# Bias rows added by full-height matmuls with a picking matrix, in a two-layer graph kernel

**Profiler page.** The page is one execution under the profiler, slowest core; times in us unless marked ns, Lnnn a source line. Parts: engine busy times, 40 slices in busy tenths (PEclk is TensorE's granted clock), DMA queues, the critical chain, the costliest instruction groups (busy, mean ns, idle before and its releaser), DMA issues. The chain is left out here.

```text
span 2775.7 us, 57517 instructions
## 1 busy us (share of the span) xinstructions
PE 2502.0 (90%) x21760; PEld 1953.2 (70%) x21760; DVE 1786.3 (64%) x3946; ACT 1420.3 (51%) x2776; POOL 792.0 (29%) x716
## 2 busy tenths in 40 slices
PE   4999889998899997998989989899898998989988
PEld 3668756687566875667756687567876678666776
DVE  5786448864588545885568745587556874568644
ACT  3774238742377324772257722576326762267522
POOL 1321243213431134211433114331153311533014
PEclk9999989999899998999989999899999999999999
DMA  7212131122411224121141211413114121231213
GB/s 244 86 49 92 58 107 58 41 92 60 113 55 44 84 62 125 42 89 54 46 125 55 98 42 36 137 43 113 47 30 124 55 100 54 57 99 53 92 56 80
DMA packets 185509, 214.87 MB, mean 77 GB/s; under 512 B 14026, under 2 KB 151763, under 8 KB 182867
## 3 DMA queue, kind: packets, MB, share of 16 engines
q1 hardware_dynamic: 185170, 210.45, 24.5%
HBM read 150.62 MB, written 31.46 MB: 66 GB/s over the span
## 5 line engine op out<-in xcount | busy, mean ns | idle before, releaser
L1144 DVE CUSTOM_DVE_ANT_0 psum<-psum,bias 128x1024 f32<-128x1024 f32 x512 | 629.4, 1231 | 278.3 <-PE psum L1231 268.1
L1240 PE MATMUL psum<-ident,prob 128*128 128x128 f32 x4096 | 571.7, 284 | 10.6 <-DVE pt L1166 10.4
L1060 ACT ACTIVATE prob<-psum,negmax 128x1024 f32<-128x1024 f32 x512 | 572.0, 1117 | 13.7 <-DVE negmax L1144 13.7
L1240 PEld LDWEIGHTS psum<-ident,prob 128*128 128x128 f32 x4096 | 453.0, 143 | 117.2 <-issue 115.7
L1071 ACT ACTIVATE pt<-psum 128x512 f32<-128x512 f32 x640 | 369.4, 597 | 200.8 <-PE psum L1240 200.8
L1231 PE MATMUL psum<-late_or_stacks 96*128 96x512 f32 x1024 | 377.5, 453 | 87.8 <-ACT prob L1060 45.0
L376 POOL TENSOR_SCALAR bias<-adj_i 128x1024 f32<-128x1024 int32 x65 | 245.7, 3779 | 736.6 <-DVE negmax L1144 555.0
L1253 PE MATMUL psum<-pt,vtok 128*32 128x128 f32 x8192 | 328.2, 279 | 3.2 <-DVE pt L1166 3.1
L433 ACT ACTIVATE tmp<-psum,cols 128x256 f32<-128x256 f32 (+1 forms) x388 | 199.4, 528 | 246.7 <-PE psum L453 123.3
L1253 PEld LDWEIGHTS psum<-pt,vtok 128*32 128x32 f32 x8192 | 193.2, 109 | 179.1 <-issue 173.2
L1166 DVE COPY pt<-psum 128x512 f32<-128x512 f32 x384 | 264.7, 689 | 13.8 <-PE psum L1240 13.8
(11 more groups left out here) (144 smaller groups left out, 4870.3 us busy)
## 6 DMA issues: line engine op xcount, KB each, us to landing
late_or_stacks<-late_weights SPq DMA_DIRECT2D x16, 2560.0 KB, 12.0
adj_i<-in_adj SPq DMA_DIRECT2D x65, 512.0 KB, 4.0
adj_i<-in_adj_t SPq DMA_DIRECT2D x64, 512.0 KB, 4.1
late_or_stacks<-qk_parts SPq DMA_DIRECT2D x216, 128.0 KB, 2.4
late_or_stacks<-q_parts SPq DMA_DIRECT2D x195, 128.0 KB, 2.6
q_parts<-qk_parts SPq DMA_DIRECT2D x34, 512.0 KB, 4.1
xin<-in_x SPq DMA_DIRECT2D x9, 1024.0 KB, 5.2
out_y<-x SPq DMA_DIRECT2D x64, 128.0 KB, 1.7
```

Source lines behind the costliest of these rows:

```text
L1060: act.activation(prob[:, s % 2, :], plan.room(("s", s)), ACT.Exp, bias=negmax[:, s:s + 1], scale=-1.0, accum_out=rowsum[:, s:s + 1]).then_ ...
L1144: dve.tensor_tensor_reduce(plan.room(("s", s)), plan.room(("s", s)), bias[:, t % 2, :], -1.0, BIG, ALU.add, ALU.min, negmax[:, s:s + 1]).t ...
L1240: ins = pe.transpose(plan.room(("t", s, i))[:, k * P:(k + 1) * P], prob[:, s % 2, (4 * i + k) * P:(4 * i + k + 1) * P], ident[:, :])
```

**Old kernel.**

| what | value |
|---|---|
| time, median of three runs | 2779.74 us |
| span of the profiled execution | 2775.7 us |
| TensorE matmul (PE) busy | 2502.0 us, 90% |
| TensorE weight load (PEld) busy | 1953.2 us, 70% |
| VectorE (DVE) busy | 1786.3 us, 64% |
| ScalarE (ACT) busy | 1420.3 us, 51% |
| two-row bias matmuls: L508, L1273, L1296 (256 columns) | 72, 64, 64 |
| two-row bias matmuls: L815 (256 columns), L805 (512 columns) | 128, 64 |
| one two-row matmul of 256 columns, median | 379 to 381 ns |
| its weight load, median | 181 ns |

**Task.**

```python
# layer 0: attention with an edge bias, then an MLP
q = nx @ wq + bq; k = nx @ wk + bk; v = nx @ wv + bv     # 8 heads of 32
attn = softmax(q k^T / sqrt(32) + where(adj > 0, 0.1 * adj * adj, -inf))
x1 = x + (attn v @ wo + bo)
hid = x1 + gelu(ln(x1) @ w1 + b1) @ w2 + b2
# layer 1: aggregation by label, then a gated update
out = relu(agg @ Wd.T + bd)
r = sigmoid(out @ Wri.T + bri + hid @ Wrh.T + brh)       # z likewise
n = tanh(out @ Wni.T + bni + r * (hid @ Wnh.T + bnh))
y = layernorm((1 - z) * n + z * hid) * gamma + beta
```

**Change tried.** The matrix of ones, of which two rows were used, becomes `pick`, three matrices of 128 x 128, each zero but for the two rows of one third. The bias matmul now takes all 128 rows of `pick` and of `rows`, which is cleared at the start. Columns and counts stay as they were.

```diff
-        ones = sb("ones", [P, P], F32R)
+        pick = sb("pick", [P, 3, P], F32R)
...
-        row_rz, row_v = rows[0:2, 0:2 * D], rows[0:2, 2 * D:3 * D]
-        row_o, row_2 = rows[32:34, 0:D], rows[32:34, D:2 * D]
-        row_ni, row_nh = rows[64:66, 0:D], rows[64:66, D:2 * D]
+        pair_at = {"rz": (0, 0, 2 * D), "v": (0, 2 * D, D), "o": (1, 0, D), "2": (1, D, D), "ni": (2, 0, D), "nh": (2, D, D)}
...
+        def bias_rows(pe, dst, name):
+            third, at, n = pair_at[name]
+            pe.matmul(dst, pick[:, third, :], rows[:, at:at + n], start=True, stop=False)
...
-                pe.matmul(p.room(key)[:, 0:D], ones[0:2, :], row_v, start=True, stop=False)
+                bias_rows(pe, p.room(key)[:, 0:D], "v")
...
-                        pe.matmul(dst, ones[0:2, :], row_rz, start=True, stop=False)
+                        bias_rows(pe, dst, "rz")
...
-                            pe.matmul(dst, ones[64:66, :], row, start=True, stop=False)
+                            bias_rows(pe, dst, w)
...
+                sp.wait_ge(rows_clear, 1)
...
-                pool.memset(ones[:, :].bitcast(F32), 1.0)
+                pool.memset(rows[:, :].bitcast(F32), 0.0).then_inc(rows_clear, 1)
+                pool.memset(pick[:, :, :].bitcast(F32), 0.0).then_inc(w_ident, 1)
...
-                pool.wait_ge(w_ident, 2)
+                pool.wait_ge(w_ident, 3)
+                for third in range(3):
+                    pool.memset(pick[32 * third:32 * third + 2, third, :].bitcast(F32), 1.0).then_inc(w_ident, 1)
+                    pool.wait_ge(w_ident, 4 + third)
...
-                        pe.matmul(plan.room(key)[:, 0:D], ones[32:34, :], row_o, start=True, stop=False)
+                        bias_rows(pe, plan.room(key)[:, 0:D], "o")
...
-                        pe.matmul(plan.room(key)[:, 0:D], ones[32:34, :], row_2, start=True, stop=False)
+                        bias_rows(pe, plan.room(key)[:, 0:D], "2")
```

**Outcome.** Faster: a run takes 3.5% less time than it did.

The changed kernel took 2683.82 us (median of 4 runs, 2680.25 to 2687.89) against 2779.17 us (2777.03 to 2785.91, 4 runs): a ratio of 0.9649, 95% interval 0.9632 to 0.9666, or 95.4 us less. The profiled execution took 2687.89 us and has a span of 2686.1 us. That is the slowest of its four runs, so the difference between the two traces (89.6 us) is 5.8 us smaller than that of the medians.

A forecast was written before the change was run, and what follows sets the result against it. TensorE, busy for 90% of the span, was taken to set the pace; 392 bias matmuls times 0.39 us gave 153 us, cut to about 130, with 1 us counted for extra clearing: 2648 us predicted, range 2615 to 2700.

The forecast's parts named there:

- The main cause: At each two-row bias matmul: its height likely makes it cost about 0.39 us more than its 256 columns need.
- The forecast's doubt: In front of each tile: the wait for a free bank stays, so 0.35 us saved per bias matmul, 137 us.
- The rival: Around bias matmuls: wait and bank change make the steps, nothing saved, 2783 us; chances 0.06 within 0.3%, 0.02 slower.
- the deduction for other engines: In the attention stage and between splits: other engines follow closely, which with the bank wait leaves about 130 of 153 us.
- The microsecond counted for the longer start: At the kernel's start: extra clearing on GpSimd while the first loads run, counted as 1 us.

**Why the prediction was right in its mechanism and too high in its gain.**

The forecast was 2648 us, in a range of 2615 to 2700; 2683.82 us was measured, a gain of 95 us where 130 was forecast.

The main cause was named rightly. A bias matmul of fewer rows stood between matmuls of 128 rows, and each such matmul cost 0.39 us more than its columns need: its weight load, and that of the matmul behind it, started only together with their matmuls and not a step ahead. With all 128 rows the three steps around it went from 0.75 to 0.36 us. With two rows put back and all else of the change kept, one run took 2789.7 us against 2777.6 before: the height is the whole of the gain. With 64 rows one run took 2780.4 us, so the cost does not shrink with the share of rows that is left out. Nor does every other height pay it. Behind a transpose, bias matmuls of 2 and of 64 rows have steps of 0.20 and 0.43 us around them; the scores' matmuls of 96 rows in the same position have 0.03 and 0.31 us, and bias matmuls of 128 rows 0.03 and 0.32.

The forecast's doubt, that the wait for a free bank in front of each tile would keep part of the step, held in one place only. It set 0.35 us as a lower value; 0.38 to 0.39 came back where nothing else was waited for, 152 us for 392 matmuls. At some tiles of the gated layer the wait for the bank did keep part of it, as told below.

The rival, that the steps come from the wait and the change of bank, fell: those are unchanged and the steps are gone.

The step that was wrong in size is the deduction for other engines: 23 us were taken off and 57 were needed. The forecast took 153 us down to about 130, on the ground that TensorE sets the pace all through the loop, and expected the loss in the attention and between the splits (the steps that divide an operand into its high and low part). (Its own terms, 2779.7 less 130 and 1 more for the start, give 2651 us and not 2648.) The attention kept 19 of its 22 us. The loss arose mainly in two other places, where TensorE does not set the pace alone.

- The values, 72 bias matmuls, 28 us: 64 of them, 25 us, inside the loop and 8 ahead of it. Before the change SyncE's queue of key, query and output transfers already ended beside them, within 0.6 us of ScalarE. TensorE became free 3 us earlier for each graph and waited those 3 us at the head of the loop, where its wait rose from 39.9 to 59.8 us. With two rows put back in the values alone the kernel took 2677.9 us against 2683.8, the same within the intervals. With a third of the key loads left out, so that the scores lack a product, it took 2648.0 us, and from the last values to the next scores it was 43.4 us where the change has 67.2 and the kernel before 44.4. So the gain was there and the transfers hid it.
- The gated layer, 192 bias matmuls, 75 us. 59 came off the stage, and 6 of those were given back in the step behind it, where TensorE waits for the next graph's normalised input. The bank that the next bias matmul writes is freed by a sigmoid, which stood on ScalarE behind an operation that waited for VectorE. With two rows put back in this layer alone the loss was 53 us and not 75. With VectorE's reciprocal moved forward the whole kernel fell to 2663.9 us and the layer from 417.7 to 400.0 us; some 5 of these 18 us were a wait that the kernel before had as well.

28 and 22 us account for 50 of the 57 us between 152 and 95. The rest is some 7 us. The MLP gained 20.5 of 25 us, and 3.5 us of what it lacks is TensorE's wait for ScalarE to read out a product (into `tmp`), which is 18.2 or 18.3 us in the three traces with small bias matmuls everywhere and 21.7 or 21.8 in the five others. The attention moves by several us from trace to trace; that part was not taken apart further.

The microsecond counted for the longer start did not show: the first scores came at 72.6 us against 73.0. Nor did the 3 us that the eight value bias matmuls ahead of the loop should give; TensorE's wait for a load of query stacks before the first scores rose from 2.3 to 5.4 us, and with fewer key loads the first scores came at 69.5 us, so there too the transfers came last.

**What to carry to other kernels.**

A matmul of 2 or of 64 rows in a stream of full-height ones cost 0.39 us more than its columns; pad it with zero rows to the full height if the operands can be laid out once. Ask the trace first: matmuls of 96 rows kept the steps of the full height here, so there was nothing to win back. Price such a change by the distance of starts across the odd matmul, and then walk stage by stage and ask who else ends beside TensorE there: a queue of transfers that was level with it takes a gain whole. Before giving up such a gain, look at the order of work on the engine that now ends last; a reciprocal moved forward was worth 19 us here.

**What was not expected of the hardware.**

A bias matmul of 64 rows cost as much as one of two: 0.21, 0.31 and 0.22 us of steps, in a kernel of 2780.4 us; the scores' matmuls of 96 rows, in the same position as some bias matmuls, kept the steps of the full height (0.03 and 0.31 us, where 64 rows gave 0.20 and 0.43). And the stationary operand of the odd matmul was not the only load that came late: the weight load behind it, of a full-height matmul, also started together with its own matmul (395.37 for both before, against 387.49 and 387.60 after), and by the starts 0.30 of the 0.39 us arises behind the odd matmul (steps of 0.31 and 0.23 us in place of 0.12), only 0.09 in front of it.
